# A two-pass final projection with every tile of transposed h kept on chip, in a fused time-mix and FP4 feed-forward kernel

## What was changed

The final projection is done in two passes, columns 0 to 511 for tiles 0 to 15, then columns 512 to 1023 for tiles 15 down to 0. All 16 tiles of transposed h get a place of their own in SBUF: some where weight buffers or XB lay. XB has 3 buffers instead of 4. Only 14 weight tiles (7 jobs) are quantised ahead of the first unit's job, all 44 unit jobs carry a weight tile, and 5 jobs of w_down's upper rows come after the last unit. Three pairs of `project` stand ahead of unit 0 and five pairs between later units. ScalarE's queue loads h, SyncE loads the last columns of tiles 0 to 5, loads x and stores the result, which is made in place in FS (8 buffers of half a tile).

```diff

+    NXB = 3
...
+    XB = [sb(f"XB{b}", [128, 2048]) for b in range(NXB)]
...
-    LEAD = 20
+
+
+    LEAD = 14
     wtiles = [("w", n, g, r) for n, (c0, w) in enumerate(CHUNKS) for r in range(w // 128) for g in range(2)]
-    dtiles = [("d", r, c0, w) for c0, w in ((0, 1024), (1024, 1024), (2048, 768)) for r in range(NCh)]
-    rights = dtiles[8:12] + wtiles[LEAD:] + dtiles[12:]
+    dblocks = ((0, 1024), (1024, 1024), (2048, 768))
+    dlow = [("d", r, c0, w) for c0, w in dblocks for r in range(4)]
+    dhigh = [("d", r, c0, w) for c0, w in dblocks for r in range(4, 8)]
+    dtiles = dlow + dhigh
+    rights = wtiles[LEAD:] + dtiles[:NU - len(wtiles) + LEAD]
+    left_over = dtiles[NU - len(wtiles) + LEAD:]
     JOBS = [(wtiles[i], wtiles[i + 1]) for i in range(0, LEAD, 2)]
-    JOBS += [(dtiles[i], dtiles[i + 1]) for i in range(0, 8, 2)]
     NLEAD = len(JOBS)
     for u in range(NU):
-        JOBS.append((("h", u), rights[u]) if u < len(rights) else (("h", u),))
+        JOBS.append((("h", u), rights[u]))
+    NUJ = len(JOBS)
+    JOBS += [(left_over[i], left_over[i + 1]) for i in range(0, len(left_over), 2)]
...
+    SLOTS = ([("s", 0), ("s", 1), ("s", 2)] + [("u", u) for u in range(9)] + [("s", 3)]
+             + [("u", u) for u in range(9, 15)] + [("s", 4)] + [("u", u) for u in range(15, 21)] + [("s", 5)]
+             + [("u", u) for u in range(21, 27)] + [("s", 6)] + [("u", u) for u in range(27, 32)] + [("s", 7)]
+             + [("u", u) for u in range(32, NU)])
+    slot_of = {what: k for k, what in enumerate(SLOTS)}
+    sums_before = {u: SLOTS[slot_of[("u", u)] - 1] for u in range(NU) if SLOTS[slot_of[("u", u)] - 1][0] == "s"}
...
+    HF = D // 2
+    STEPS = [(0, i) for i in range(NT)] + [(1, i) for i in reversed(range(NT))]
+    NSTEP = len(STEPS)
+    NSX, NFS = 4, 8
     nc.sbuf_base = base_xq
-    sL = [sb(f"sL{b}", [128, D]) for b in range(3)]
-    xL = [sb(f"xL{b}", [128, D]) for b in range(3)]
-    FS = [sb(f"FS{b}", [128, D]) for b in range(2)]
+    sL = [sb(f"sL{b}", [128, HF]) for b in range(NSX)]
+    xL = [sb(f"xL{b}", [128, HF]) for b in range(NSX)]
+    FS = [sb(f"FS{b}", [128, HF]) for b in range(NFS)]
...
+    NA = 18 * 128
+
+
+    def stored(eng, v):
+
+        for k in (v - 1, v):
+            eng.wait_ge(hqT_out[k % 2], 16 * (k // 2 + 1))
+
+    def load_head(eng, i):
+
+        stored(eng, 28 + i // 2)
+        eng.dma_start(hqT[i][:, 0:NA], hqT_d.ap()[i, :, 0:NA]).then_inc(hA_in[i], 16)
+
+    def load_tail(eng, i):
+
+        stored(eng, 36 + i // 2)
+        eng.dma_start(hqT[i][:, NA:NF], hqT_d.ap()[i, :, NA:NF]).then_inc(hB_in[i], 16)
+
+    def load_whole(eng, i):
+
+        stored(eng, 36 + i // 2)
+        eng.dma_start(hqT[i][:, :], hqT_d.ap()[i, :, :]).then_inc(hA_in[i], 16)
+
+    def x_load(k):
+        q, i = STEPS[k]
+        if k >= NSX:
+            sp.wait_ge(y_ready2, k - NSX + 1)
+        sp.dma_start(xL[k % NSX][:, :], x_h.ap()[128 * i:128 * (i + 1), HF * q:HF * (q + 1)]
+                     ).then_inc(x_back[k % NSX], 16)
+
+    def s_load(k):
+        q, i = STEPS[k]
+        if k >= NSX:
+            pool.wait_ge(fs_ready, k - NSX + 1)
+        pool.dma_start(sL[k % NSX][:, :], s_d.ap()[128 * i:128 * (i + 1), HF * q:HF * (q + 1)]
+                       ).then_inc(s_in[k % NSX], 16)
+
+    def out_store(k):
+        q, i = STEPS[k]
+        sp.wait_ge(y_ready2, k + 1)
+        sp.dma_start(out_h.ap()[128 * i:128 * (i + 1), HF * q:HF * (q + 1)], FS[k % NFS][:, :]
+                     ).then_inc(y_out[k % NFS], 16)
+
+    EVACS = {NJ - 2: 4, NJ - 1: 4}
+    SUMS_AMID = 4
...
+            if NUJ - 4 <= q < NUJ - 1:
+                u = q - NUJ + 4 + 36
+                for i in (2 * (u - 36), 2 * (u - 36) + 1):
+                    load_tail(sp, i)
+            if q == NUJ - 1:
+                sp.wait_ge(gateup_done, NU)
+                for k in range(NSX):
+                    x_load(k)
+        for k in range(NSTEP):
+            out_store(k)
+            if k + NSX < NSTEP:
+                x_load(k + NSX)
...
-    def project(i):
-        off = D * (i % 2)
-        if i >= 2:
-            pe.wait_ge(s_moved, i - 1)
-        for c in range(NCh):
-            if i == 0:
-                pe.wait_ge(nrm_ready, c + 1)
-            for q in range(2):
-                last = pe.matmul(P0[:, off + 512 * q:off + 512 * (q + 1)],
-                                 nrm[:, S * c + 128 * i:S * c + 128 * (i + 1)],
-                                 woT[:, D * c + 512 * q:D * c + 512 * (q + 1)],
-                                 start=(c == 0), stop=(c == NCh - 1))
+
+    def slot_free(k):
+
+        if k >= 2:
+            kind, v = SLOTS[k - 2]
+            if kind == "s":
+                pe.wait_ge(s_moved, 2 * v + 2)
+            else:
+                pe.wait_ge(silu_ready, v + 1)
+                pe.wait_ge(up_ready, v + 1)
+
+    def project(k, v):
+        ps = PS[k % 2]
+        for a in range(2):
+            i = 2 * v + a
+            for c in range(NCh):
+                if i == 0:
+                    pe.wait_ge(nrm_ready, c + 1)
+                for q in range(2):
+                    last = pe.matmul(ps[:, D * a + 512 * q:D * a + 512 * (q + 1)],
+                                     nrm[:, S * c + 128 * i:S * c + 128 * (i + 1)],
+                                     woT[:, D * c + 512 * q:D * c + 512 * (q + 1)],
+                                     start=(c == 0), stop=(c == NCh - 1))
         last.then_inc(s_done, 1)
 
-    def gate_up(u):
+    def gate_up(k, u):
         n, c0, w, ti = UNITS[u]
-        ps = PS[(u + 1) % 2]
-        if u >= 2:
-            pe.wait_ge(silu_ready, u - 1)
-            pe.wait_ge(up_ready, u - 1)
+        ps = PS[k % 2]
         if ti == 0:
...
+                if u + 3 in (38, 39, 40):
+                    for i in (2 * (u - 35), 2 * (u - 35) + 1):
+                        if i == 5:
+                            act.wait_ge(s_out[0], 16 * (NT // 2))
+                            act.wait_ge(s_out[1], 16 * (NT // 2))
+                        load_head(act, i)
+            if u == NU - 2:
+                act.wait_ge(gateup_done, NU)
+                load_whole(act, 6)
+                load_whole(act, 7)
+            if u == NU - 1:
+                act.wait_ge(hp_ready, 2 * NU)
+                load_whole(act, 8)
+                load_whole(act, 9)
             rounds(q_of_unit[u])
+        k = 0
+        for q in range(NUJ, NJ):
+            if q == NUJ:
+                load_whole(act, 10)
+                load_whole(act, 11)
+            if q == NUJ + 1:
+                load_whole(act, 12)
+            for _ in range(EVACS.get(q, 0)):
+                final_silu(k)
+                k += 1
+            rounds(q)
+        act.wait_ge(rounded, NJ)
+        for i in (13, 14, 15):
+            load_whole(act, i)
+        for k in range(k, NSTEP):
+            final_silu(k)
...
+    def bank(k):
+        return PS[k % 8 // 4][:, 512 * (k % 4):512 * (k % 4 + 1)]
+
+    def final_silu(k):
+        act.wait_ge(down_done, k + 1)
+        if k >= NFS:
+            act.wait_ge(y_out[k % NFS], 16 * (k // NFS))
+        act.activation(FS[k % NFS][:, :], bank(k), AF.Silu).then_inc(f_ready, 1)
+
+    def final_sum(k):
+        vec.wait_ge(f_ready, k + 1)
+        vec.wait_ge(s_in[k % NSX], 16 * (k // NSX + 1))
+        vec.tensor_mul(FS[k % NFS][:, :], FS[k % NFS][:, :], sL[k % NSX][:, :]).then_inc(fs_ready, 1)
+        vec.wait_ge(fs_ready, k + 1)
+        vec.wait_ge(x_back[k % NSX], 16 * (k // NSX + 1))
+        vec.tensor_add(FS[k % NFS][:, :], FS[k % NFS][:, :], xL[k % NSX][:, :]).then_inc(y_ready2, 1)
...
     def pe_D():
+        def down(k, n0, n1):
+            q, i = STEPS[k]
+            if k >= 8 and n0 == 0:
+                pe.wait_ge(f_ready, k - 7)
+            if n0 == 0:
+                pe.wait_ge(hA_in[i], 16)
+            if n1 == NNC and i < 6:
+                pe.wait_ge(hB_in[i], 16)
             for n in range(n0, n1):
+                last = pe.matmul(bank(k), hqT[i][:, 128 * n:128 * (n + 1)],
+                                 wdT[:, D * n + HF * q:D * n + HF * (q + 1)],
+                                 start=(n == 0), stop=(n == NNC - 1))
+            if n1 == NNC:
+                last.then_inc(down_done, 1)
 
         pe.wait_ge(silu_ready, NU - 1)
         pe.wait_ge(up_ready, NU - 1)
+        landed(pe, d_job(range(4), 2048))
+        for k in range(8):
+            if k == 4:
+                pe.wait_ge(silu_ready, NU)
+                pe.wait_ge(up_ready, NU)
+            down(k, 0, 16)
+        landed(pe, d_job(range(4), NF))
+        for k in range(8):
+            down(k, 16, NNC)
+        for k in range(8, NSTEP // 2):
+            down(k, 0, NNC)
+        landed(pe, d_job(range(4, 8), 2048))
+        for k in range(NSTEP // 2, NSTEP // 2 + 4):
+            down(k, 0, 16)
+        landed(pe, d_job(range(4, 8), NF))
+        for k in range(NSTEP // 2, NSTEP // 2 + 4):
+            down(k, 16, NNC)
```

(135 more changed lines are left out.)

99 lines of the change are left out of this document (18 added, 81 removed).

## What the kernel has to compute

```python
xn = layernorm(x)
s  = attn(xn)                 # mix with the row before, r/k/v projections, scan,
                              # per-head norm, then normed @ W_o.T
def fp4_linear(x, w):         # both sides rounded to FP4 in blocks of 16
    return fp4_quant_dequant(x) @ fp4_quant_dequant(w).T
h  = silu(fp4_linear(xn, w_gate)) * fp4_linear(xn, w_up)    # [2048, 2816]
out = x + s * silu(fp4_linear(h, w_down))
```

## The kernel as it stood

| | |
|---|---|
| median of 3 runs | 983.43 us (980.29 to 985.27) |
| profiled execution: time, span of the slowest core | 977.73 us, 976.7 us |
| spans of the 8 cores | 971.4 to 976.7 us |
| busy: PE, DVE, ACT, POOL | 73%, 83%, 65%, 27% |
| chain that ended last, by engine | DVE 45%, issue 19%, PE 16%, ACT 13% |
| 480 to 600 us: PE, DVE, ACT busy | 104.83, 115.17, 86.76 of 120 us |
| 860 to 900 us: PE, DVE busy, DMA share | 39.79, 14.08 of 40 us, 1.00 |

### One profiled run, no edit

The page is one execution under the profiler, slowest core; times in us unless marked ns, Lnnn a source line. Parts: engine busy times, 40 slices in busy tenths (PEclk is TensorE's granted clock), DMA queues, the critical chain, the costliest instruction groups (busy, mean ns, idle before and its releaser), DMA issues.

```text
span 976.7 us, 10741 instructions; the slowest of 8 cores (971.4 to 976.7 us)
## 1 busy us (share of the span) xinstructions
PE 710.8 (73%) x3206; PEld 322.7 (33%) x3266; DVE 810.2 (83%) x634; ACT 638.9 (65%) x547; POOL 266.9 (27%) x267
## 2 busy tenths in 40 slices
PE   0000469777788724898788888888888997999996
PEld 0000123323333301354533333333333442444443
DVE  5989998898999889999999999999999998233322
ACT  6986987888777883767777777777777775211010
POOL 3751021122211110111134444444444445111100
PEclk9999979888898875999799999999999997999999
DMA  7993547333113296999856565565665547899771
GB/s 197 184 257 119 140 108 129 33 33 33 19 15 33 77 246 151 259 307 292 198 140 162 162 161 160 160 160 157 161 158 146 151 124 205 236 328 327 267 237 64
DMA packets 210010, 158.63 MB, mean 162 GB/s; under 512 B 178960, under 2 KB 178960, under 8 KB 209952
## 3 DMA queue, kind: packets, MB, share of 16 engines
q1 hardware_dynamic: 172688, 109.87, 43.8%
q0 software_dynamic: 37264, 48.07, 19.8%
HBM read 92.37 MB, written 36.70 MB: 132 GB/s over the span
## 4 chain that ended last, share of the span: by engine, by line
DVE 45%; issue 19%; PE 16%; ACT 13%; SPq 3%; DMA 2%; DVEq 1%; ACTq 0%; POOL 0%; POOLq 0%
PE P L1114 16%; DVE QO L1054 12%; DVE AM L1032 12%; DVE RA L1044 5%; SPq L288 2%; DVE At L691 2%; ACT BE L629 2%; DVE kmax L360 2%; DVE Bt L671 2%; ACT BE L627 2%; ACT BE L631 2%; ACT RG L619 2%; DMA xt<-x 1%; DVE SA L1038 1%; DVE Yt L675 1%
## 5 line engine op out<-in xcount | busy, mean ns | idle before, releaser
L964 PE MATMUL P<-wT,xqT 128*128 128x512 bf16 (+1 forms) x1510 | 311.9, 363 | 49.5 <-ACT sE L1010 46.5
L964 PEld LDWEIGHTS P<-wT,xqT 128*128 128x128 bf16 x1536 | 148.6, 98 | 212.9 <-issue 66.9
L569 PE MATMUL P<-mix_k,wk 128*128 128x512 bf16 x249 | 71.5, 451 | 152.9 <-DVE mix_k L477 109.7
L1114 PE MATMUL P<-wdT,hqT 128*128 128x512 bf16 x690 | 154.1, 384 | 7.6 <-DMA hqT<-hqT_d 6.8
L988 ACT ACTIVATE XB<-XB,big 128x2048 f32<-128x2048 uint16 (+2 forms) x58 | 111.0, 1914 | 60.2 <-DVE XB L1046 60.2
L1046 DVE SCALAR_TENSOR_TENSOR XB<-XB,RA 128x2048 f32<-128x2048 f32 (+2 forms) x58 | 126.6, 2182 | 6.0
L1032 DVE TENSOR_REDUCE AM<-XB 128x128 f32<-128x2048 f32 (+2 forms) x58 | 125.8, 2169 | 2.9 <-POOL XB L913 2.9
L1054 DVE SCALAR_TENSOR_TENSOR QO<-QU,SA 128x2048 bf16<-128x2048 bf16 (+2 forms) x58 | 126.1, 2175 | 1.6 <-ACT QU L993 1.6
L910 POOL TENSOR_TENSOR XB<-GS,sE 128x768 f32<-128x768 f32 x44 | 79.9, 1815 | 137.3 <-DVE QO L1054 137.3
L993 ACT ACTIVATE QU<-XB,nbig 128x2048 uint16<-128x2048 f32 (+2 forms) x58 | 111.0, 1914 | 8.7 <-DVE QO L1054 0.4
L1114 PEld LDWEIGHTS P<-wdT,hqT 128*128 128x128 bf16 x704 | 69.4, 99 | 92.2 <-issue 10.9
(11 more groups left out here) (125 smaller groups left out, 905.5 us busy)
## 6 DMA issues: line engine op xcount, KB each, us to landing
XB<-wg SPq DMA_DIRECT2D x22, 512.0 KB, 3.9
XB<-wu SPq DMA_DIRECT2D x22, 512.0 KB, 4.0
hqT_d<-HT POOLq DMA_DIRECT2D x44, 256.0 KB, 2.8
hqT<-hqT_d SPq DMA_DIRECT2D x12, 704.0 KB, 9.0
xt<-x SPq DMA_DIRECT2D x16, 512.0 KB, 9.5
XB<-wd SPq DMA_DIRECT2D x16, 512.0 KB, 4.5
xL<-x SPq DMA_DIRECT2D x16, 512.0 KB, 8.5
sL<-s_d POOLq DMA_DIRECT2D x16, 512.0 KB, 11.4
```

The costliest lines, as they stand in the source:

```text
L569: last = pe.matmul(ps[:, p_off + 512 * q:p_off + 512 * (q + 1)], wch[w][c % 2][:, 128 * j:128 * (j + 1)], mix[w][:, S * j + t_off + 512 * ...
L964: last = pe.matmul(ps[:, 1024 * g + w * a:1024 * g + w * (a + 1)], xqT[:, D * (ti + a) + 128 * j:D * (ti + a) + 128 * (j + 1)], wT[n % 3][ ...
L1114: last = pe.matmul(ps[:, off + 512 * q:off + 512 * (q + 1)], hqT[i % 4][:, 128 * n:128 * (n + 1)], wdT[:, D * n + 512 * q:D * n + 512 * (q ...
```

## Expected

VectorE was taken to set the pace from 480 us until the last gate/up unit, TensorE after it. Last unit 37 us earlier, 11 lost in waits, 4 returned by the tail: 30 us faster, 953 us, range 937 to 969.

## Measured

Faster: a run takes 3.1% less time than it did.

The kernel after took 952.0 us in the median (949.53 to 952.99, 4 runs), the kernel before, run beside it, 981.86 us. The ratio is 0.9694, 95% interval 0.9649 to 0.9738: about 30 us less, within 26 to 34. The profiled execution has spans of 936.9 to 951.7 us on the eight cores (before: 971.4 to 976.7).

What follows compares the result with a forecast made beforehand.

Steps and rivals of the forecast that it cites:

- Each full job costs VectorE about 7.8 us: Ahead of the last gate/up unit: a full quantisation job takes VectorE 7.8 us, so seven fewer jobs take out 55 us.
- The last unit would end 37 us earlier: End of the gate/up units: the last one was put at 770 us instead of 807.4 us.
- not all of the 50 us can be had: Gate/up units: TensorE near full, and each of five inserted pairs delaying the order by 2 us or more, limit the gain.
- The bound of 753 us: TensorE's eight projection pairs and 44 units, 368 us from 384.57 us, end at 753 us at best.
- The waits of the final projection would be 18 us: TensorE in the final projection: about 10 us idle for h tiles 6 and 7, 8 for 13 to 15, against 6.85 before.
- The matmuls of the final projection would keep their 154 us: Final projection: TensorE's computing time after the last unit stays at 154 us.
- The tail would be 4 us shorter: End of the kernel: silu, product, sum and store of only half a tile return about 4 us.
- The strongest way to the other side: Inserted pairs cost their full 7.07 us (35 us), crowded transfers add 20 us of waits: about 995 us; slower had chance 0.06.

## Review

### Why the prediction was right, and where its terms were off

The main cause of the measured gain is the one forecast: seven fewer quantisation jobs ahead of the last gate/up unit. On the slowest core that unit ended at 754.8 us instead of 807.4, on the middle of the eight cores at 755.0 instead of 805.3. With 7 jobs ahead the kernel takes 0.9694 of before. With 10 jobs ahead, and three of the eight projection pairs still between the units, it took 964.07 us (0.9835), and on the middle core the last unit ended at 776.0 us. With the order of before put back (14 jobs and all pairs ahead, the rest of the change kept) it took 1000.91 us (1.0211), and the last unit ended at 811.6 us on the middle core. So two passes, resident h, half tiles and the new queues bring no time by themselves: in that last run the final projection took 173.7 us on the slowest core, against 169.3 before. That the pairs between the units are needed as well is not shown, as no run had 7 jobs and all pairs ahead.

The forecast was 953 us, 30 us faster; the median measured was 952.0, and against its own runs of before 30 us faster, with an interval of 26 to 34. A match within 1 us is luck: on the slowest core two terms were off by some 15 us each, with opposite sign, and a bound behind one of them was misread.

**Each full job costs VectorE about 7.8 us: right.** A job of 2,048 columns still takes 2.28 + 2.29 + 2.29 + 0.95 us. With three more of them ahead of the units the last unit ended 21 us later, 7 us for each.

**The last unit would end 37 us earlier: too little, it was 52.6 (50.3 on the middle core).** The step that failed was "not all of the 50 us can be had": the prediction took 2 us or more off for each of the five projection pairs put between units, and ended 17 us above the 753 us at which it said TensorE could end at best. The trace showed 0.59 us of idle time behind a pair, and none behind the fifth. VectorE's 50 us were had in full. TensorE's idle time ahead of the units' matmuls fell from 49.5 to 11.2 us, since the pairs, spread evenly, took up the slack of about 1.1 us that TensorE had per unit.

**The bound of 753 us was itself read wrong.** It counted 368 us, for eight pairs and 44 units of 7.07 us, from 384.57 us, but that row was cut off by the window of its view. The first projection began at 380.35 us before and at 379.80 us after, and the pairs and units took 58.3 + 306.5 = 365 us. That gives about 745 us, and the last unit ended 10 us above it. That it ended within 2 us of the 753 is chance.

**The waits of the final projection would be 18 us: too little, they were 33.0 on the slowest core and 20.8 to 25.0 on the seven others.** The prediction named 10 us for tiles 6 and 7 of h and 8 us for tiles 13 to 15. Measured on the slowest core were 2.00 us for tile 6 and 5.33 us for tile 13, less than forecast. Three others it did not have: 10.97 us for the last columns of tile 4 (3.4 to 11.9 us on the other cores), whose load stood on SyncE's queue behind a transpose that held it for 7.08 us; 9.90 us for an accumulator that ScalarE emptied late (7.8 to 12.4); 3.85 us for w_down (0.9 to 3.6). ScalarE's program had the first silu of the final projection behind the rounding of the third deferred job. Moved two jobs earlier, this wait fell to 2.21 us, but the wait for tile 13 and the tiles behind it rose from 5.33 to 12.12 us, and the kernel took the same (0.9688 of before).

**What the term had wrong was when a load is requested, not how long it takes.** It took a load of h at 9.0 us, and the median of the ten loads was again 9.0 us. But the DMA engines were full from 775 to 850 us (share 1.02 against 0.66 before), one store of h took 14.95 us (2.9 in the median of all), and one issue of a transpose held SyncE's queue for 7.08 us (1.2 us in quiet stretches). The loads behind them in ScalarE's and SyncE's queues left late. With most bytes of tiles 6 to 15 not loaded, the wait for tile 4's last columns, which were still loaded in full, fell from 10.97 to 3.51 us, and the kernel took 939.74 us (0.9598 of before). With the five deferred jobs left out instead it took 940.49 us (0.9609), although the share stayed at 1.00. With the loads issued by GpSimd instead of ScalarE it took 957.18 us (0.9779); so taking the in-order waits away from ScalarE, which had idled 8.02 and 11.55 us there, was no help, though each load then took 11.9 us in the median. The five deferred jobs thus cost some 8 us where they stand; ahead of the units they would cost about 7 us each.

**The matmuls of the final projection would keep their 154 us: 159.4.** The mean granted clock from 775 to 850 us was 0.84 against 0.93 before, so more of that stretch passed at the lower of the clock's two levels (1.2 GHz, the higher is 2.4). It was lowest, 0.68, from 800 to 820 us, where TensorE was busy for 6.89 us; from 600 to 775 us, with hardly a pause, it was 1.00.

**The tail would be 4 us shorter: 3.0.** From 7.6 to 4.6 us behind the last matmul.

**The strongest way to the other side did not come.** It had each inserted pair cost a full 7.07 us because two accumulator slots leave no room; 0.59 us was measured. Its other half, 20 us more of waits from crowded transfers, came in part: on the slowest core the waits grew by 25.4 us where 11 were forecast, on the middle core by 17.

What stays open: less traffic in that stretch together with the earlier silus was not tried, so whether the accumulator wait is then worth its 12 us isn't shown. Nor is it shown which transfers delay which; either of two large parts taken away gave 8 to 9 us, and both together were not tried.

### What to carry to other kernels

When one engine sets the pace of a stage and is idle in the next, look for work that the stage does not need yet: moved behind, the seven jobs here returned their full VectorE time, about 50 us. Add up the second engine's work as a lower bound, and take its start from a view whose window isn't cut there: here the bound was read 4 us late. A guessed price for each interruption (2 us or more) was off where the interrupted engine had slack: 0.59 us was measured. And in the stage that receives the work, follow each queue in order. The loads themselves took as long as before (9.0 us in the median), but they left late, behind stores and transposes that took longer in full DMA engines.

### What the runs showed of the hardware

SyncE's issue of a DMA transpose took 1.2 us through most of the kernel and 7.08 and 7.89 us in the stretch in which the DMA engines were full, and the issues behind it on that queue came only after it: the loads of h's last columns and of w_down left late.

A full share went with different rates. From 775 to 850 us, with transposes and a store or load of h beside them, the engines moved 232 GB/s at a share of 1.02; from 880 to 920 us, without transposes, 315 GB/s at 0.98. The transposes alone may not be the reason: from 400 to 430 us in the kernel before, with eight transposes, it was 294 GB/s at 1.10.

The spread between cores differed too: 936.9 to 951.7 us in the kernel after and 932.8 to 939.3 us with the bytes of h taken away. Since the slowest core is the metric, those bytes cost 12.4 us there and 7.0 us on the middle core.
